# Two of the four transposes of a recurrence step placed behind the last level's inner products

## What was changed

`turn` is called twice: the transposes of tiles 0 and 1 ahead of level 5's inner products, those of tiles 2 and 3 between the inner products and level 5's merge. The semaphore `s_T` is raised by the last transpose, as before. The program order of the other engines is the same.

```diff
-            def turn(i, p):
+            def turn(i, p, ys):
                 pe.wait_ge(s_sc, i + 1)
                 wait(pe, s_maskk, 2 * i)
-                for y in range(4):
+                for y in ys:
                     m = pe.transpose(pT[0][:, y * 128:y * 128 + 128], RBK[:, p, y], c["eye"][:, :])
-                m.then_inc(s_T, 1)
+                if y == 3:
+                    m.then_inc(s_T, 1)
...
                 if inv: merge(i, p, 4)
-                if front: turn(*f)
-                if inv:
-                    inner(i, p, 5)
-                    merge(i, p, 5)
+                if front: turn(*f, (0, 1))
+                if inv: inner(i, p, 5)
+                if front: turn(*f, (2, 3))
+                if inv: merge(i, p, 5)
```

## The computation

```python
def step(S, inp):                      # S: one 64 x 64 state per image, 3136 steps
    r_t, dec_t, k_t, v_t, kk_t, a_t = inp
    b_t = kk_t * a_t
    sa = jnp.einsum('bvk,bk->bv', S, -kk_t)
    S = S * dec_t[:, None, :] + sa[:, :, None] * b_t[:, None, :] + v_t[:, :, None] * k_t[:, None, :]
    o_t = jnp.einsum('bvk,bk->bv', S, r_t)
    return (S, o_t)
...
o = (o - mu) * jax.lax.rsqrt(var + EPS) * gn_w + gn_b
o = o + jnp.sum(r * k * r_k, axis=-1, keepdims=True) * v
return o * g @ W_o
```

## Where the time went without the edit

| | |
|---|---|
| time, median of 3 | 3978.81 us (3977.83 to 3998.22) |
| profiled execution: its time, its span | 3966.31 us, 3964.5 us |
| TensorE (PE) busy | 3649.6 us, 92% |
| VectorE (DVE) busy | 3168.9 us, 80% |
| ScalarE (ACT) busy | 2771.5 us, 70% |
| from 620 to 720 us, inside the recurrence: PE, DVE, ACT busy | 95.86, 80.11, 51.95 us of 100 |
| granted TensorE clock in that stretch | 1.00 |
| first and last start of the transposes | 346.9 and 1123.5 us |

### One profiled run, no edit

The page is one execution under the profiler, slowest core; times in us unless marked ns, Lnnn a source line. Parts: engine busy times, 40 slices in busy tenths (PEclk is TensorE's granted clock), DMA queues, the critical chain, the costliest instruction groups (busy, mean ns, idle before and its releaser), DMA issues. The chain is left out here.

```text
span 3964.5 us, 75172 instructions
## 1 busy us (share of the span) xinstructions
PE 3649.6 (92%) x22051; PEld 2341.4 (59%) x22051; DVE 3168.9 (80%) x6031; ACT 2771.5 (70%) x5885; POOL 490.8 (12%) x1082
## 2 busy tenths in 40 slices
PE   8978999999969998999999999999999999998375
PEld 4547888888847774555555555555555555556265
DVE  4666788888867777989989989989999899998454
ACT  4554555555537666889889889888888888984132
POOL 0000333333320000000000000000000000002757
PEclk9988999999979998999999999999999999997587
DMA  6610000000010002001000000000000000001232
GB/s 98 96 27 2 6 8 8 8 8 8 9 38 10 9 1 71 32 0 5 5 0 9 5 0 5 5 0 5 5 0 5 5 0 5 0 0 33 67 84 63
DMA packets 210930, 73.89 MB, mean 19 GB/s; under 512 B 193888, under 2 KB 203360, under 8 KB 210816
## 3 DMA queue, kind: packets, MB, share of 16 engines
q1 hardware_dynamic: 203584, 61.49, 7.7%
q0 software_dynamic: 7232, 10.95, 0.9%
HBM read 36.70 MB, written 29.33 MB: 17 GB/s over the span
## 5 line engine op out<-in xcount | busy, mean ns | idle before, releaser
L2147 DVE TENSOR_TENSOR D_El<-D_E,D_Eh 128x896 f16<-128x896 f32 x1372 | 1498.2, 1092 | 216.7 <-ACT D_E L2132 192.9
L2132 ACT ACTIVATE D_E<-D_pS 128x896 f32<-128x896 f32 x1372 | 1241.4, 916 | 0.0
L2131 ACT ACTIVATE D_Eh<-D_pS 128x896 f16<-128x896 f32 x686 | 629.0, 917 | 213.0 <-PE D_pO L2109 208.3
L2091 PE MATMUL D_pS<-D_qhi,Fhl 128*128 128x448 f16 x2744 | 743.9, 353 | 5.3 <-DMA D_qlo<-Fhl 5.3
L2109 PE MATMUL D_pO<-D_Eh,ftok 128*128 128x448 f16 x2744 | 743.2, 352 | 1.6 <-DVE D_El L2147 1.5
L2091 PE MATMUL D_pS<-D_qlo,Fhl 128*128 128x448 f16 x2744 | 743.9, 353 | 0.0
L2109 PE MATMUL D_pO<-D_El,ftok 128*128 128x448 f16 x2744 | 743.1, 352 | 0.0
L2145 DVE CAST D_Eh<-D_E 128x896 f16<-128x896 f32 x686 | 425.4, 620 | 0.0
L2091 PEld LDWEIGHTS D_pS<-D_qhi,Fhl 128*128 (+1 forms) x2744 | 268.6, 98 | 256.5 <-DMA D_qlo<-Fhl 5.6
L2109 PEld LDWEIGHTS D_pO<-D_Eh,ftok 128*128 (+1 forms) x2744 | 266.2, 98 | 259.2 <-DVE D_El L2147 9.6
L2091 PEld LDWEIGHTS D_pS<-D_qlo,Fhl 128*128 (+1 forms) x2744 | 268.7, 98 | 251.1 <-issue 0.9
(11 more groups left out here) (349 smaller groups left out, 4885.6 us busy)
## 6 DMA issues: line engine op xcount, KB each, us to landing
expert_rows<-D_zeros SPq DMA_DIRECT2D x32, 265.4 KB
A_xa<-in_x SPq DMA_DIRECT2D x16, 224.0 KB, 4.6
A_xb<-in_x SPq DMA_DIRECT2D x16, 224.0 KB, 5.7
E_rest<-expert_rows SPq DMA_DIRECT2D x24, 146.0 KB, 3.4
h_tokens<-A_hst SPq DMA_DIRECT2D x28, 112.0 KB, 2.0
A_hin<-h_tokens SPq DMA_DIRECT2D x28, 112.0 KB, 2.8
R_hin<-h_tokens SPq DMA_DIRECT2D x98, 32.0 KB, 2.2
h_rwkv<-R_ho SPq DMA_DIRECT2D x98, 32.0 KB, 1.9
```

The source lines that it names most:

```text
L2091: m = pe.matmul(pS[:, r % 3, half, 0:QH], keys, q[:, b % 2, half * QH:half * QH + QH], start=(q is qhi), stop=(q is qlo))
L2131: act.activation(Eh[:, r % 3], pS[:, r % 3, :, 0:QH], ACT.Exp, scale=1.0 / (FS * FS))
L2132: act.activation(E[:, r % 3], pS[:, r % 3, :, 0:QH], ACT.Exp, scale=1.0 / (FS * FS), accum_out=den[:, bass.ds(b * U + n, 1)]).then_inc(s_E, 1)
L2147: dve.tensor_tensor(El[:, r % 3], E[:, r % 3], Eh[:, r % 3], ALU.subtract).then_inc(s_lo, 1)
```

## Timing with the edit

The edit hardly moved the run time (+0.48%).

| | before | after |
|---|---|---|
| time, median of 20 | 3979.93 us | 4000.05 us |
| ratio, 95% interval | | 1.0048 (1.0036 to 1.0061) |
| span of the profiled execution | 3964.5 us | 3990.3 us |
| first to last start of the transposes | 776.6 us | 800.0 us |
| TensorE busy in that stretch | 746.82 us | 749.39 us |

The kernel is slower by 19 us by the ratio and 20 us by the medians. The traces put the loss into the recurrence: it is 23.4 us longer, 0.49 us for each of the 48 steps, while TensorE's busy time there grows by only 2.6 us. So nearly all that was added is waiting, not work.

What follows compares the result with a forecast made beforehand. The prediction took TensorE, 96% busy, to be held at level 5's merge by the Ys copies in ScalarE's program order: 3978.8 us plus 48 steps x 0.45 us = 21.6 us gave 4000.4 us, range 3991 to 4008.

Steps and rivals of the forecast that it cites:

- The Ys copies are held by ScalarE's program order, not by their operands.: End of the step: Ys copies come only after the turned bank's 0.60 us copy, though the first inner product finishes earlier.
- The copies, the merge and the next products start 0.45 us later.: End of the step: four inner matmuls ahead of the last transpose delay the bank's copy and all that follows by 0.45 us.
- four inner matmuls at 0.11 us: TensorE, ahead of the last transpose: inner matmuls run at the transposes' and merges' pace, about 0.11 us each, 0.45 us together.
- The merge's wait grows from 0.35 to about 0.8 us.: TensorE at level 5's merge: the wait for the Ys copies grows from 0.35 to about 0.8 us, with nothing else queued.
- Nothing in the next step wins the delay back.: Next step: VectorE's mask work and everything else follow from the products, so the 0.45 us delay stays.
- The rival that the forecast named: Recurrence: a chain not passing the merge holds the period, time stays at 3979 us; within 0.5% had 0.40 overall.
- The inner products may have to wait for level 4's sums.: Level 5's inner products, started earlier, may wait a little for the sums just ahead of them; no size given.
- Sum: 48 x 0.45 = 21.6 us, 4000.4 us.: Whole kernel: 48 recurrence steps, each 0.45 us longer, add 21.6 us to 3978.8 us, giving 4000.4 us.
- the base: Whole kernel before the change: its time taken as 3978.8 us, to which 21.6 us was added.
- Slower by over 0.5% was called likelier than within 0.5%.: Whole kernel: chances were slower by over 0.5% 0.57, within 0.5% 0.40, faster by over 0.5% 0.03.
- the bound: Whole kernel: the limit of 0.5% slower, 3998.7 us, to which the forecast time lay close.

## Afterwards

### Why the prediction was right

The main cause of the slowdown is shown: the change puts four matmuls ahead of the last transpose, ScalarE's copy of the transposed bank starts 0.49 us later, the two small copies to `Ys` (level 5's inner products) come behind it in ScalarE's program order, and TensorE's merge waits for them 0.80 us per step instead of 0.35, 21.4 us over 48 steps. The 2.6 us by which TensorE's busy time grew account for the rest of the recurrence's 23.4 us to within a microsecond. With only ScalarE's order turned round, Ys copies first, the same TensorE program needed 764.4 us for the recurrence instead of 800.0, against 776.6 before the change.

- *The Ys copies are held by ScalarE's program order, not by their operands.* Right. In the changed kernel the inner products start 0.22 us earlier after the first transpose, and the Ys copies still 0.49 us later. The Trainium skill, "PSUM — Partial Sum Buffer", section "Engine vs sequencer instructions", states that ScalarE's queue is strict FIFO; the trace agrees: ScalarE stays idle for 1.41 us until the bank is ready and takes up no Ys copy meanwhile, though with the two exchanged in its program order the first one started 0.46 us after its product, which here would have been 0.45 us ahead of the bank's copy. One row was read loosely: the Ys copies were said to come only after the 0.60 us of the bank's copy, but before the change they started 0.49 us after its start, 0.11 us ahead of its end, and the same 0.49 us after the change. The sum doesn't use it.
- *The copies, the merge and the next products start 0.45 us later.* Right in kind, a little small: 0.49 us each. The forecast counted four inner matmuls at 0.11 us, called the pace of the transposes and merges, but the trace of before already has 0.12 us for a transpose (four in 0.49 us). After the change the four inner matmuls took 0.49 us, from their start at 1015.27 to that of the second pair of transposes at 1015.76. With only the fourth transpose moved behind them they took 0.45 us.
- *The merge's wait grows from 0.35 to about 0.8 us.* Right: 0.80 us. The wait grows by 0.45 us and the merge comes 0.49 us later; the other 0.04 us are TensorE's own, whose busy time grew by 2.6 us, 0.05 us per step.
- *Nothing in the next step wins the delay back.* Right: the products are 0.49 us later, and the recurrence is 23.4 us longer, 0.49 us per step. The rival that the forecast named, a step whose length is held by a chain that doesn't pass the merge, would have left it at 776.6 us.
- *The inner products may have to wait for level 4's sums.* Not in this change, where two transposes still cover the time that these sums on VectorE need. With all four transposes behind the inner products the wait was there, 0.34 us per step, and the recurrence 809.4 us.
- *Sum: 48 x 0.45 = 21.6 us, 4000.4 us.* Measured 4000.05 us against 3979.93; by the ratio 19 us (14 to 24). The even match owes something to chance: the base was taken 1.1 us lower, the term of 21.6 us is 1.8 us below what the recurrence lost in the traces, and the executions of either kernel spread over more than 30 us, longer where their mean granted clock is lower, which the forecast did not have.
- *Slower by over 0.5% was called likelier than within 0.5%.* The sum lay at the bound, and the ratio of 1.0048 came out just inside it; the interval reaches over both sides.

What goes by the number of transposes moved is small: with only the fourth transpose behind the inner products, the recurrence already lost 21.0 us of the 23.4. The bank's copy started 1.13 us after the first transpose there, 1.18 with two moved and 0.69 before: 0.44 and 0.49 us per step, which over 48 steps is 21.1 and 23.5 us.

### What to carry to other kernels

Before work is moved on one engine, read the program order of the engine that consumes it: here a 0.60 us copy stood ahead of two 0.2 us copies on which TensorE's next instruction depended, and moving the producer of the large copy back by four matmuls delayed all of them. If an exchange of two producers is wanted, exchange their consumers with it: TensorE's new order with ScalarE's old one cost 23.4 us, with ScalarE's order exchanged as well the recurrence was 12.2 us shorter than before. ScalarE's exchange alone, with TensorE as before, gave 9.8 of these 12.2 us, so it was the order of the two kinds of copies that mattered most. And in this program the semaphore is raised by the last transpose of the group; moving one transpose of four cost nearly as much (21.0 us) as moving two.

### What the runs showed of the hardware that was not expected

The whole kernel's time did not always follow its recurrence. With ScalarE's order exchanged (the two Ys copies ahead of the bank's copy) and the transposes unsplit the recurrence was 9.8 us shorter, and the whole kernel the same; with one transpose moved the kernel was 36 us slower (1.0091) and its recurrence 21.0. The difference lies in the dense expert stage behind the recurrence, whose code is the same in all kernels. From its first to its last product with the first weights (`C_pH`) it took 298.4 us in the trace of before, 298.5 with the change, 313.0 with ScalarE's order exchanged and the transposes split, 312.9 with all four transposes behind the inner products, and 329.6 in the two kernels just named. The windows of the kernel with one transpose moved show what happened there:

```profile
1290.00:1320.00 30.00, 28.33 (x224) 24.06 (x222) 25.02 (x48) 21.29 (x33) 0.00 (x0) 0.97 0.10 28
1320.00:1350.00 30.00, 30.00 (x147) 23.55 (x146) 11.67 (x24) 12.31 (x20) 0.00 (x0) 0.50 0.00 1
1350.00:1380.00 30.00, 30.00 (x165) 24.70 (x165) 17.90 (x37) 15.07 (x23) 0.00 (x0) 0.67 0.01 2
```

The column before the DMA share is the granted clock: it falls to 0.50, the lower of its two levels (1.2 of 2.4 GHz), for the whole of one window. TensorE was busy 28.33 of 30 us in the window ahead of it; the idle rest is one wait of 1.67 us for ScalarE, and the fall comes right behind it (the clock is 1.00 up to 1318 and 0.61 over the next 2 us):

```profile
1317.65 0.36 PE L1430 MATMUL C_pH<-Fhl,CW_W 128*128 128x448 f16 x1 [1.67 <-ACT C_G L1500]
```

In the kernel before, the same part of the stage ran at 1.00 throughout, though the same wait stands there:

```profile
1303.00:1333.00 30.00, 29.29 (x247) 23.72 (x246) 24.23 (x55) 22.82 (x37) 0.00 (x0) 1.00 0.00 1
1333.00:1363.00 30.00, 27.61 (x242) 23.18 (x242) 22.08 (x42) 19.49 (x32) 0.00 (x0) 1.00 0.01 2
```

```profile
1341.62 0.36 PE L1429 MATMUL C_pH<-Fhl,CW_W 128*128 128x448 f16 x1 [1.68 <-ACT C_G L1499]
```

Each of these six traces has four such waits of 1.67 or 1.68 us in this stage. In the traces of before and of the change the clock stayed at 1.00 through all eight of them; in the other four traces it fell within 2 us of the end of each of the sixteen. Most falls lasted 4 to 12 us. One in each of the two traces with 329.6 us lasted over 50, with TensorE busy for all of it: from 1320 to 1370 us, 50.00 us busy at a granted clock of 0.50 in the kernel with one transpose moved.

By its mean clock the kernel before has it as well, though its one profiled execution shows none of it. Its 19 executions beside the experiments fall into three groups: 3963.64 to 3967.82 us at a mean granted clock of 0.952 to 0.954, 3973.51 to 3978.76 us at 0.949 to 0.951, and 3997.70 to 3999.66 us at 0.943 or 0.944. Between executions with like clocks the whole kernels differ much as their recurrences do: at 0.943 to 0.944 the kernel before has a mean of 3998.7 us, the kernel with ScalarE's order exchanged and the split 3985.2 us (13.5 less, its recurrence 12.2) and the one with that exchange alone 3988.1 us (10.6 less, its recurrence 9.8); with one transpose moved the two executions at 0.945 have 4018.1 us (19.4 more, its recurrence 21.0). What decides whether the clock falls behind these waits, and whether a shifted recurrence makes it more frequent, stays open. For a change of 0.5% in one stage the length of that stage in the trace is the better measure.

A transpose of 128 x 128 float32 took 273 ns here (median of 196). The Trainium skill, "TensorE: Matmul & The Clock Gate", section "Part 4: PE-mode transpose", has about 275 ns for a bf16 one within a kernel; the float32 one of this trace comes out the same.
